# Routed experts of the first block: routing weights spread over the inner rows, sums kept in one PSUM bank

### What is the reference?

```python
def swiglu(h):
    g = jnp.minimum(h[..., ::2], LIMIT)
    l = jnp.clip(h[..., 1::2], -LIMIT, LIMIT)
    return g * jax.nn.sigmoid(ALPHA * g) * (l + 1.0)

# for each expert e, over tokens x (T, 128); w1, w3: (256, 128), w2: (128, 128)
h = (x @ w1[e].T + b1[e]) * (x @ w3[e].T + b3[e])
y = swiglu(h) @ w2[e].T + b2[e]
# cw: softmax of the gate's logits, kept for the chosen two of the eight
out = sum(cw[:, e] * y[e] for e in range(8)) + y_shared
```

### What does the change do?

The routing weights are written by the routing to every sixteenth column of a 128-wide tile, whose column 8 (the shared expert) holds ones, and are turned by a full transpose, so that each weight's row stands on a partition of its own, 16 apart. The w2 biases are laid out on the same rows. For each routed expert a matmul with one column of the identity, repeated, over 32 rows spreads the expert's weights over 128 partitions; ScalarE copies the result to SBUF, and POOL multiplies the gated half by it before VectorE opens the gate. All down products and the biases then add up in PSUM bank 6, which the next norm reads. A unit's two products share one bank. The shared expert comes first, then the even, then the odd experts. The small products for the next block move to the stage's end. VectorE's order is interleaved anew, and its products no longer lie between the steps of the routing.

```diff
             pool.memset(net.turned[:], 0.0).then_inc(cleared, 1)
-            pool.memset(net.neg[1][:], 0.0)
+            pool.memset(net.neg[1][:], 0.0).then_inc(cleared, 1)
             pool.wait_ge(net.landed["first"], 16)
             for i, name in enumerate(("L0a_dskip", "L0a_cout")):
                 pool.tensor_scalar(net.diagonals[i], w["ident"][:], w[name][:, 0:1], None, ALU.mult).then_inc(diagonals, 1)
             net.diagonals_ready = (diagonals, 2)
-            pool.wait_ge(cleared, 3)
+            pool.wait_ge(cleared, 4)
             pool.memset(net.kpad[:, :, :, HD:HD + 1], 1.0).then_inc(cleared, 1)
-            net.ends["pool"] = (cleared, 3)
+            pool.memset(net.cw_rows[:, :, HD:HD + 1], 1.0).then_inc(cleared, 1)
+            net.ends["pool"] = (cleared, 6)
...
-    n = E + 1
+    n, RING = E + 1, 3
+    order = (E, 0, 2, 4, 6, 1, 3, 5, 7)
+    ROUNDS = (order[1:4], order[4:7], order[7:9])
+    ACC, TURN, SPREAD = 6, 7, (7, 4, 5)
+    JOINED, CENTRED = 4, 5
     h1 = [big[:, i, 0:TOK] for i in range(2)]
+    weighed = [big[:, i, TOK:2 * TOK] for i in range(2)]
     prod = [[big[:, 2 + half, j * TOK:(j + 1) * TOK] for j in range(2)] for half in range(2)]
     gated, sig = ([big[:, i, j * TOK:(j + 1) * TOK] for j in range(2)] for i in (4, 5))
     act_out = [big[:, 6 + i, 0:TOK] for i in range(2)]
...
         @block.tensor
         def _(pe):
             net.after(pe, "pe")
...
+            gate_logits(net, pe, TURN, w["L0f_gate"][:], False, logits_ready)
+
+            def ups(i):
+                for half in range(2):
+                    u = 2 * i + half
+                    if u >= RING:
+                        pe.wait_ge(prod_ready, u - RING + 1)
+                    pe.matmul(PS[:, u % RING, 0:TOK], w["L0f_w1"][:, order[i], half, :], net.UT[:], start=True, stop=True, skip_group_check=True)
+                    pe.matmul(PS[:, u % RING, TOK:2 * TOK], w["L0f_w3"][:, order[i], half, :], net.UT[:], start=True, stop=True,
+                              skip_group_check=True).then_inc(up, 1)
+
+            def down(i):
+                pe.wait_ge(a_ready, i + 1)
                 for t in range(NT):
-                    ins = pe.matmul(PS[:, 6 + e % 2, t * P:(t + 1) * P], act_out[e % 2][:, t * P:(t + 1) * P],
-                                    w["L0f_w2"][:, e, :], start=True, stop=True)
+                    ins = pe.matmul(PS[:, ACC, t * P:(t + 1) * P], act_out[i % 2][:, t * P:(t + 1) * P], w["L0f_w2"][:, order[i], :],
+                                    start=False, stop=i == n - 1, skip_group_check=True)
                 ins.then_inc(y_ready, 1)
 
...
+            def spread_weights(r):
+                if r:
+                    pe.wait_ge(spread_taken, 2 * r)
+                for x, bank in zip(ROUNDS[r], SPREAD):
+                    rows, at = slice(x // 2 * 32, x // 2 * 32 + 32), x * P // E
+                    ins = pe.matmul(PS[:, bank, 0:TOK], bc(w["ident"][rows, at:at + 1], [32, P]), weights[rows, :], start=True, stop=True,
+                                    skip_group_check=True)
+                ins.then_inc(spread, 1)
+
+            ups(0)
+            ups(1)
+            pe.wait_ge(weights_ready, 1)
+            for t in range(NT):
+                ins = pe.transpose(PS[:, TURN, t * P:(t + 1) * P], net.cw_rows[:, t, :], w["ident"][:])
+            ins.then_inc(turned, 1)
+            for i in range(2, n):
+                ups(i)
+                if i == 2:
+                    pe.wait_ge(weights_taken, 1)
+                    for t in range(NT):
+                        pe.matmul(PS[:, ACC, t * P:(t + 1) * P], weights[:, t * P:(t + 1) * P], w["L0f_b2"][:], start=t == 0, stop=False,
+                                  skip_group_check=True)
+                if i - 2 < len(ROUNDS):
+                    spread_weights(i - 2)
+                if i == n - 1:
                     pe.wait_ge(net.landed["l1_mixer"], 16)
...
+                    pe.wait_ge(spread_taken, 2 * len(ROUNDS))
+                    pe.matmul(PS[:, JOINED, 0:w["g_up"].shape[1]], w["g_downT"], w["g_up"], start=True, stop=True).then_inc(joined_w, 1)
+                down(i - 2)
+            pe.wait_ge(placed_w, 2)
+            pe.wait_ge(*net.scaled_centre_ready)
+            pe.matmul(PS[:, CENTRED, 0:w["g_wqkv"].shape[1]], net.scaled_centre[:], w["g_wqkv"], start=True, stop=True).then_inc(centred_w, 1)
             down(n - 2)
             down(n - 1)
             net.ends["pe"] = (y_ready, n)
-            net.ends["prepared"] = (taken_w, 1)
 
         @block.scalar
         def _(act):
             net.after(act, "act")
+
             def take_h1(u):
                 act.wait_ge(up, u + 1)
                 if u >= 2:
                     act.wait_ge(prod_ready, u - 1)
-                act.activation(h1[u % 2], PS[:, 2 * (u % 3), 0:TOK], ACT.Identity,
-                               bias=w["L0f_b1"][:, u // 2, u % 2:u % 2 + 1]).then_inc(h1_ready, 1)
+                act.activation(h1[u % 2], PS[:, u % RING, 0:TOK], ACT.Identity,
+                               bias=w["L0f_b1"][:, order[u // 2], u % 2:u % 2 + 1]).then_inc(h1_ready, 1)
+
+            def take_spread(r):
+                act.wait_ge(spread, r + 1)
+                at, left = 3 * r, len(ROUNDS[r]) - 1
+                act.activation(spread_w[:, at, :], PS[:, SPREAD[0], 0:TOK], ACT.Identity).then_inc(spread_taken, 1)
+                act.activation(spread_w[:, at + 1:at + 1 + left, :], PS[:, SPREAD[1]:SPREAD[1] + left, 0:TOK], ACT.Identity).then_inc(spread_taken, 1)
 
             act.wait_ge(centred, 1)
             routing_exp(net, act, "all", exp_ready)
             take_h1(0)
             take_h1(1)
             load_table(net, act, ACT.Sigmoid)
-            for e in range(n):
-                if e == 1:
+            for i in range(n):
+                if i + 1 < n:
+                    take_h1(2 * i + 2)
+                    if i == 0:
+                        act.wait_ge(turned, 1)
+                        act.activation(weights[:], PS[:, TURN, 0:TOK], ACT.Identity).then_inc(weights_taken, 1)
+                    elif i <= len(ROUNDS):
+                        take_spread(i - 1)
+                    take_h1(2 * i + 3)
+                else:
                     act.wait_ge(joined_w, 1)
...
+                    for j, at in enumerate((P, 2 * P + VW)):
+                        width = (VW, 2 * VW)[j]
+                        act.activation(w["g_wqkv"][:, at:at + width], PS[:, JOINED, j * VW:j * VW + width], ACT.Identity).then_inc(placed_w, 1)
+                act.wait_ge(gate_ready, i + 1)
+                if i >= 2:
+                    act.wait_ge(a_ready, i - 1)
+                act.activation(sig[i % 2], gated[i % 2], ACT.Sigmoid, scale=1.702).then_inc(sig_ready, 1)
             load_table(net, act, ACT.Sqrt)
-            net.ends["act"] = (sig_ready, n)
+            act.wait_ge(centred_w, 1)
+            act.activation(w["g_wqkv"], PS[:, CENTRED, 0:w["g_wqkv"].shape[1]], ACT.Identity).then_inc(taken_w, 1)
+            net.ends["act"] = (taken_w, 1)
 
         @block.gpsimd
         def _(pool):
             net.after(pool, "pool")
-            for e in range(n):
-                pool.wait_ge(prod_ready, 2 * e + 2)
-                pool.tensor_scalar(prod[1][e % 2], prod[1][e % 2], 7.0, -7.0, ALU.min, ALU.max).then_inc(lin_ready, 1)
+            for i in range(n):
+                if i:
+                    pool.wait_ge(gate_ready, i + 1)
+                    pool.wait_ge(spread_taken, 2 * ((i - 1) // 3) + (1 if (i - 1) % 3 == 0 else 2))
+                    if i >= 3:
+                        pool.wait_ge(opened, i - 1)
+                    pool.tensor_tensor(weighed[i % 2], gated[i % 2], spread_w[:, i - 1, :], ALU.mult).then_inc(weighed_ready, 1)
+                pool.wait_ge(prod_ready, 2 * i + 2)
+                pool.tensor_scalar(prod[1][i % 2], prod[1][i % 2], 7.0, -7.0, ALU.min, ALU.max).then_inc(lin_ready, 1)
             net.ends["pool"] = (lin_ready, n)
 
         @block.vector
...
             net.after(dve, "dve")
             chain = Chain(dve, dve_chain)
 
...
+            def product(i, half):
+                u = 2 * i + half
+                dve.wait_ge(h1_ready, u + 1)
+                if half and i >= 2:
+                    dve.wait_ge(a_ready, i - 1)
+                dve.scalar_tensor_tensor(out=prod[half][i % 2], in0=PS[:, u % RING, TOK:2 * TOK], scalar=w["L0f_b3"][:, order[i], half:half + 1],
+                                         in1=h1[u % 2], op0=ALU.add, op1=ALU.mult).then_inc(prod_ready, 1)
+
+            def gate(i):
+                dve.wait_ge(prod_ready, 2 * i + 1)
+                if i >= 2:
+                    dve.wait_ge(sig_ready, i - 1)
+                dve.tensor_scalar(gated[i % 2], prod[0][i % 2], 7.0, None, ALU.min).then_inc(gate_ready, 1)
+
+            def open_gate(i):
+                dve.wait_ge(lin_ready, i + 1)
+                if i:
+                    dve.wait_ge(weighed_ready, i)
```

(75 more changed lines are left out.)

### What did one profiled run look like?

How to read it: one execution, slowest core, us unless ns; L and a number is a source line. 1 busy time by engine, 2 the same in 40 slices (tenths; PEclk the granted TensorE clock), 3 DMA queues, 4 the chain that set the end, 5 groups by cost and what they waited for, 6 DMA issues and landing times.

```text
span 326.0 us, 7822 instructions; the slowest of 8 cores (320.5 to 326.0 us)
## 1 busy us (share of the span) xinstructions
PE 280.8 (86%) x3182; PEld 189.7 (58%) x3182; DVE 183.4 (56%) x546; ACT 149.5 (46%) x270; POOL 23.8 (7%) x47
## 2 busy tenths in 40 slices
PE   2787977998888997999899989987989999987883
PEld 1445763654536555899565547554547777775352
DVE  4357796526356546121464464754746695884564
ACT  5336452564622463655324545523535684431360
POOL 4001120100000003200000010000021000010110
PEclk9999996999979999999999999999997599999998
DMA  7999999300000000000000000000000000000000
GB/s 186 303 334 334 328 334 349 135 2 0 2 2 0 2 2 1 3 0 2 0 0 2 2 2 2 0 4 2 1 1 4 2 2 2 2 4 2 1 2 16
DMA packets 2307, 19.33 MB, mean 59 GB/s; under 512 B 224, under 2 KB 864, under 8 KB 1376
## 3 DMA queue, kind: packets, MB, share of 16 engines
q1 hardware_dynamic: 2272, 18.84, 17.9%
HBM read 18.71 MB, written 0.13 MB: 58 GB/s over the span
## 4 chain that ended last, share of the span: by engine, by line
PE 66%; DVE 20%; ACT 6%; issue 5%; DMA 2%; DVEq 1%; SPq 0%; ACTq 0%
PE PS L324 9%; PE PS L1767 6%; PE PS L1788 5%; PE PS L1296 3%; PE PS L1215 3%; PE PS L1179 2%; PE PS L1306 2%; PE PS L2159 2%; PE PS L944 2%; PE PS L1272 2%; PE PS L945 2%; DMA masks<-in_masks 2%; PE PS L2127 2%; DVE turned L1410 1%; PE PS L2147 1%
## 5 line engine op out<-in xcount | busy, mean ns | idle before, releaser
L324 PE MATMUL PS<-masks 128*128 128x512 bf16 x186 | 52.4, 404 | 9.0 <-DMA masks<-in_masks 1.4
L182 ACT ACT_TABLE_LOAD x32 | 41.1, 1283 | 1.3 <-PEq L2900 0.7
L324 PEld LDWEIGHTS PS<-masks 128*128 128x128 bf16 x186 | 16.6, 103 | 35.1 <-issue 6.0
L1396 ACT ACTIVATE big<-PS 128x1536 f32<-128x1536 f32 (+2 forms) x15 | 17.6, 1194 | 21.4 <-PE PS L1296 21.4
L1215 PE MATMUL PS<-masks 128*128 128x256 bf16 (+1 forms) x104 | 19.6, 287 | 2.4 <-DVE qk L1414 1.5
L1410 DVE TENSOR_REDUCE turned<-PS 128x4 f32<-128x512 f32 (+1 forms) x16 | 14.6, 954 | 6.9 <-PE PS L1272 6.9
L1814 ACT ACTIVATE big<-PS,w_l_attend 128x256 f32<-128x256 f32 x32 | 13.6, 478 | 10.5 <-PE PS L1788 10.5
L1788 PE MATMUL PS<-UT,w_l_up 128*128 128x256 f32 x64 | 15.4, 384 | 0.4 <-ACT big L1814 0.4
L1767 PEld LDWEIGHTS PS<-w_l_down,big 128*128 128x128 f32 x128 | 15.3, 192 | 0.3
L1215 PEld LDWEIGHTS PS<-masks 128*128 128x128 bf16 x104 | 9.2, 97 | 10.8 <-issue 3.8
L1767 PE MATMUL PS<-w_l_down,big 128*128 128x128 f32 x128 | 15.4, 275 | 0.0
(11 more groups left out here) (408 smaller groups left out, 561.1 us busy)
## 6 DMA issues: line engine op xcount, KB each, us to landing
w_l_up<-in_l_up SPq DMA_DIRECT2D x2, 2048.0 KB, 32.9
w_l_down<-in_l_down SPq DMA_DIRECT2D x2, 2048.0 KB, 38.4
w_l_experts<-in_l_experts SPq DMA_DIRECT2D x1, 3038.0 KB, 14.5
w_l<-in_l SPq DMA_DIRECT2D x1, 2993.5 KB, 54.7
w_l_attend<-in_l_attend SPq DMA_DIRECT2D x1, 1724.0 KB, 22.1
w_l_mixer<-in_l_mixer SPq DMA_DIRECT2D x1, 913.0 KB, 46.2
w_l_mixer<-in_l_mixer SPq DMA_DIRECT2D x1, 689.0 KB, 16.2
masks<-in_masks SPq DMA_DIRECT2D x1, 272.0 KB, 5.1
```

The source lines that it names most:

```text
L182: act.preload_act_table(func)
L324: pe.matmul(self.PS[:, bank, :], self.ident_bf[:], self.masks[:, 0:512].bitcast(BF16), start=True, stop=True)
L1396: act.activation(ex[g % 2][:, :, c0:c1], PS[:, base:base + 4, c0:c1], ACT.Exp, scale=scale).then_inc(exp_ready, 1)
```

### How fast was the old version?

| | before |
|---|---|
| median of three runs | 326.64 us |
| the profiled execution, its own time | 327.8 us |
| span of its slowest core (core 5) | 326.0 us |
| the eight spans | 320.5 to 326.0 us |
| PE, DVE, ACT, POOL busy | 280.8, 183.4, 149.5, 23.8 us |

### Faster or slower?

Faster: a run takes 1.6% less time than it did.

The changed kernel takes 0.9844 of the time before (95% interval 0.9801 to 0.9887), about 5.1 us less of 326.7. The profiled execution took 323.57 us, the span of its slowest core (core 4) was 321.8 us, and the eight spans were 316.5 to 321.8 us.

What follows compares the result with a forecast made beforehand. Bound by TensorE's queue, every second expert by ScalarE and VectorE; experts 19.5, biases 0.6, spreading 1.5, transposes 0.3, start 1.0, tail 2.8 end at 47.9 against 52.60; 4.7 less 0.8 gives 3.9: 322.7 us (321.0 to 325.5).

Steps and rivals of the forecast that it cites:

- TensorE's queue bounds the stage, at 2.17 us an expert without waits: Expert stage: an expert that meets no wait costs TensorE 2.17 us, so nine experts take 19.5 us.
- Three rounds of spreading at 0.5 us: TensorE's queue: spreading matmuls on different rows can overlap, so each round costs 0.5 us, 1.5 us in the sum.
- The fourth unit starts 1.0 us later, as the routing now ends before the first product: Stage's start: with the routing ended before the first product, the fourth unit starts about 1.0 us later.
- The tail: Stage's end: copy, product, clamp, two gatings and the last matmul take 2.8 us.
- 0.8 us off for ScalarE and POOL: Taken off the 4.7 us gain, for POOL and ScalarE's copies of 0.5 to 0.7 us between h1 copies.
- The way to the other side: Expert loop: POOL's entry makes 3.0 us an expert against 2.57, giving 327.6 us; chance of slower by over 0.2%: 0.08.

### Why was the prediction right, and where its terms were not?

The forecast was 322.7 us, 3.9 us less, with a range of 321.0 to 325.5; measured was a ratio of 0.9844 (0.9801 to 0.9887), 5.1 us less. Direction and range held. The main cause of the outcome: TensorE's queue no longer waits for VectorE, which had two weighted additions per expert between its gatings. With those additions put back into the changed kernel, the ratio was 0.998 instead of 0.984 and the experts' stage 2.95 us longer, 0.93 in its middle (from the third expert's first up product to the ninth's) and 2.02 in its tail (from there to the next norm's statistics). What takes their place, the spreading, costs 2.69 us, so that in the changed order the replacement by itself gains only 0.3 us. The rest of the gain is separate from it: 2.2 us at the front (from the first up product to the third expert's) by order, 1.9 us by the clock, and what is left, 1.2 us, by waits of the old order in middle and tail. No run takes out these last ones alone; with the two small products moved to the end of the unchanged kernel, 0.9 us of its middle went.

- "TensorE's queue bounds the stage, at 2.17 us an expert without waits": right. With the spreading left out, the changed kernel runs through six experts in 13.49 us, six times 2.17 and the biases' 0.45. TensorE's waits inside the stage fell from 5.3 us to 0.8 on the slowest cores.
- "Three rounds of spreading at 0.5 us": too small. Leaving them out took 2.69 us from the stage. A round cost 0.83 or 0.84 us: 0.64 for the spread itself, 0.09 and 0.11 more for the matmuls ahead of it and behind it; another 0.2 us lie behind the last round, where a down product waits for VectorE. I priced the overlap of matmuls on different rows, but not the change to and from it. The Trainium skill, "TensorEngine Tiling (Array Packing)", section Key Properties, says that changing the tiling mode drains TensorE; the longer step ahead of a spread agrees (0.52 for 0.43 us, from 31.55 to 32.07, with ScalarE's copies of the round before done at 30.70). The one behind it (0.55 for 0.44) does not tell, since it stands at 38.09 us too, where nothing was spread and a down product had waited for VectorE. With this term, the stage's middle gained nothing: 16.21 us before, 16.18 after.
- "The fourth unit starts 1.0 us later, as the routing now ends before the first product" (a unit is a pair of up products): too large, and read as a cost only. TensorE's wait there is 0.54 us. What the step left out is that the weights are ready 1.9 us earlier (2.95 us after the first up product, for 4.82), and that before it was their chain of turn, copy and biases that held the third expert. The front was 4.56 us. With the biases ahead of the third expert again it was 5.74 (the middle gave back 0.45 of this), and with the routing cut in two besides 6.34, read on two cores. The unchanged kernel with its two small products moved to the end has 6.36, and with them in place 6.78. So the front's 2.22 us are 1.2 for the biases' place, 0.6 for the routing and 0.4 for the small products.
- "The tail": right within 0.3 us. With the three down products that lie in it the forecast has 5.85 us from the ninth expert's first up product to the end of the last matmul; the trace has 5.57 (42.98 to 48.55).
- "0.8 us off for ScalarE and POOL": with the spread and its copies left out and POOL's product in place nothing of it shows, and with them no more than the 0.2 us behind the last round; the spreading took it. From the first up product to the last matmul's end the forecast had 26.55 us with this allowance, the trace has 26.32. So it was luck that the stage's gain, forecast at 3.9 us, was measured at 4.0: the spreading was 1.2 us too small, the wait at the start 0.5 too large, and an allowance given for another reason covered most of the rest.
- What the sum left out: the clock. Before, TensorE was busy 0.80 of 2 us in the tail and then ran at half speed (granted 0.50 to 0.53 on core 5, 1.2 of 2.4 GHz) into the next block. Filling the waits of the unchanged kernel's tail with ten idle matmuls made the tail 0.33 and the next block's start 1.54 us shorter on the mean, ratio 0.9952 (0.9916 to 0.9989); the changed kernel's next block takes the same 8.95 us. This is more than the 1.2 us between the 3.9 forecast and the 5.1 measured, whose interval is wider than that (3.7 to 6.5 us); the profiled execution lost 1.3 us again far behind the stage, for a reason that is open. The dip stood in the profile of before: PEclk 6 in the seventh slice, 0.83 in the table of stretches. The Trainium skill, "TensorE: Matmul & The Clock Gate", section What's actually happening, says that the clock is set by "how busy the PE has been recently"; this trace agrees, with 0.80 of 2 us busy up to 51 us at a granted 1.00, and 0.53 in the next 2 us.
- What holds the clock in the changed kernel is no single part. In one profiled execution each, the next block's start was slowed on eight of eight cores before and on none after; on six with only the small products moved to the end, on five with only the additions left out, on three with the additions put back into the changed kernel, and on one with its small products put back to the front.
- The way to the other side, POOL in the loop at 3.0 us an expert, did not come: POOL's product took 0.78 and the clamp 0.41 us, and without the spread TensorE kept 2.17 us an expert with both.

The additions were not worth as much in the old order. Left out of the kernel before, with nothing in their place, they freed 0.78 us in the middle and 1.33 in the tail; a wait of 1.22 us for the small products and others of the old order remained.

### What carries over to other kernels?

Cut the traces of two kernels at the same few events and compare stretch by stretch on every core: here four numbers told that a change of many parts gained at both ends, nothing in its middle, and won 1.5 us in a block that it does not touch. Price a replacement by its place in the busiest queue, changeovers included, and not by the operation alone. Where the clock line of the page shows a dip behind a quiet tail, count what comes after the tail too, and try filling its waits first, as it costs a few lines.

### What did the runs show of the hardware?

The clock can fall behind a quiet stretch at the front as well, and not on every core alike. With the two small products taken out of the front of the unchanged kernel, four of eight cores lost 1.1 to 2.4 us between the third and the ninth expert, with granted clocks of 0.55 to 0.85 in windows of 4 us between 26 and 34 us, while the other four kept 1.00 and lost nothing, with the same program and the same work. Core 0, which fell, had TensorE busy 0.99 of 2.0 us from 24 to 26 us; core 3, which did not, 1.08. What decides between them was not tested. The changed kernel, with waits of 0.8 us in all, had the same stretches on all eight cores within 0.02 us.

Three matmuls over 32 rows each, on different rows and 256 columns wide, started within 0.02 us of one another and took 0.64 us of TensorE's queue; two of them took 0.63 us.
